# Moving a subtraction from GpSimd to VectorE, and two channel maxima from VectorE to ScalarE, in a fused convolution, attention and expert kernel

**Profile.** How to read it: one execution, slowest core, us unless ns; L and a number is a source line. 1 busy time by engine, 2 the same in 40 slices (tenths; PEclk the granted TensorE clock), 3 DMA queues, 4 the chain that set the end, 5 groups by cost and what they waited for, 6 DMA issues and landing times.

```text
span 787.0 us, 20792 instructions
## 1 busy us (share of the span) xinstructions
PE 635.9 (81%) x6748; PEld 499.6 (63%) x6748; DVE 577.8 (73%) x1756; ACT 495.6 (63%) x954; POOL 481.0 (61%) x488
## 2 busy tenths in 40 slices
PE   0157888888888888888879999996999999999644
PEld 0034555555555555455548888986899999999533
DVE  3335689999989999878865867884566576666677
ACT  0114567777877777767748878774777777777000
POOL 4000005766667777676765677777777777777750
PEclk9987799999989999989969999999899999999655
DMA  7842134655455555555226444445454444456998
GB/s 205 207 135 84 56 112 134 171 169 168 136 158 155 158 163 155 146 143 148 86 74 117 81 86 81 97 94 118 103 104 97 97 99 95 92 98 160 295 363 285
DMA packets 137297, 108.71 MB, mean 138 GB/s; under 512 B 98451, under 2 KB 119447, under 8 KB 137202
## 3 DMA queue, kind: packets, MB, share of 16 engines
q1 hardware_dynamic: 120290, 75.00, 38.0%
q0 software_dynamic: 13888, 26.03, 12.2%
q10 hardware_dynamic: 3024, 6.43, 2.3%
HBM read 45.26 MB, written 42.85 MB: 112 GB/s over the span
## 4 chain that ended last, share of the span: by engine, by line
PE 26%; DVE 24%; POOL 17%; issue 12%; ACT 9%; DMA 8%; SPq 4%; DVEq 0%; POOLq 0%; ACTq 0%
POOL expert_rows L568 13%; PE pair_d L822 7%; DVE st L1150 4%; POOL dispatched_rows L558 3%; DMA out<-seen_g 3%; PE pair_c L805 3%; ACT p_area L908 3%; PE pair_a L624 3%; PE pair_b L805 3%; DMA conv_planes<-conv_y 2%; DVE xb_x L1448 2%; DMA expert_rows<-conv_y,dest 2%; PE pair_c L678 1%; DVE p_area L1274 1%; PE pair_d L636 1%
## 5 line engine op out<-in xcount | busy, mean ns | idle before, releaser
L558 POOL DMA_INDIRECT dispatched_rows<-p_area,pos x224 | 217.3, 970 | 105.4 <-issue 72.6
L568 POOL DMA_INDIRECT expert_rows<-conv_y,dest x210 | 227.7, 1084 | 74.4 <-issue 60.7
L822 PE MATMUL pair_d<-w,xb_x 128*128 x2520 | 170.4, 221 | 0.1
L1007 ACT ACTIVATE xb_x<-seen_g 128x512 f16<-128x512 f32 x210 | 121.0, 626 | 59.0 <-PE pair_d L822 57.1
L822 PEld LDWEIGHTS pair_d<-w,xb_x 128*128 128x128 f16 x2520 | 154.1, 99 | 2.7 <-issue 0.2
L1448 DVE TENSOR_TENSOR xb_x<-seen_g,xb_x 128x512 f16<-128x512 f32 x210 | 135.7, 687 | 18.7 <-ACT xb_x L1007 18.2
L1464 DVE TENSOR_TENSOR conv_y<-pair_d,share 128x256 f32<-128x256 f32 x105 | 44.5, 423 | 67.3 <-PE pair_d L822 64.7
L542 POOL TENSOR_TENSOR conv_y<-conv_y 128x784 f16<-128x784 f32 x16 | 26.2, 1635 | 98.7 <-ACT conv_y L889 98.5
L624 PE MATMUL pair_a<-conv_y,p_area 128*32 128x392 f16 x1152 | 67.1, 377 | 23.8 <-DMA conv_y<-conv_planes 16.8
L805 PE MATMUL pair_b<-xrt,w 128*128 128x256 f16 x636 | 79.3, 275 | 0.8 <-DMA xrt<-dispatched_rows 0.8
L805 PE MATMUL pair_c<-xrt,w 128*128 128x256 f16 x624 | 78.6, 277 | 0.0
(11 more groups left out here) (234 smaller groups left out, 1113.6 us busy)
## 6 DMA issues: line engine op xcount, KB each, us to landing
conv_y<-conv_planes SPq DMA_DIRECT2D x64, 225.0 KB, 4.2
xb_x<-in_x SPq DMA_DIRECT2D x32, 392.0 KB, 4.6
p_area<-expert_rows SPq DMA_DIRECT2D x12, 784.0 KB, 15.9
conv_planes<-conv_y SPq DMA_DIRECT2D x32, 225.0 KB, 3.4
t_all<-p_area SPq DMA_DIRECT2D x16, 392.0 KB, 3.1
out<-seen_g ACTq DMA_DIRECT2D x16, 392.0 KB, 8.2
t_all<-in_L_ffn_W SPq DMA_DIRECT2D x16, 256.0 KB, 6.1
dispatched_rows<-p_area,pos POOLq DMA_INDIRECT x224
```

The source lines that it names most:

```text
L558: pool.indirect_dma_start(xs, bass.IndirectOffsetOnAxis(ap=pos[:, u, t, k:k + 1].bitcast(U32), axis=0), rows[:, u, t, :].bitcast(U32), Non ...
L568: pool.indirect_dma_start(ys, bass.IndirectOffsetOnAxis(ap=dest[:, place, slot, s:s + 1].bitcast(U32), axis=0), y[:, t % STORE_DEEP, s, :] ...
L822: last = T.matmul(dst, ghl[:, t % 2, gp, f * TILE + s * P:f * TILE + (s + 1) * P], w2[:, wp, bass.ds(w0 + f * P, P)], start=False, stop=(f ...
L1007: A.activation(ghl[:, t % 2, 0, h * 2 * TILE:(h + 1) * 2 * TILE], half_of(g, t, h), ACT.Copy).then_inc(S["g_hi_ready"], 1)
```

**Timings so far.**

| what | value |
|---|---|
| time, median of 3 runs | 784.76 us (783.88 to 799.83) |
| profiled execution, time | 788.84 us |
| profiled execution, span | 787.0 us |
| mean granted TensorE clock | 0.922 |
| busy PE / DVE / ACT / POOL | 635.9 / 577.8 / 495.6 / 481.0 us |
| chain that ended last, by engine | PE 26%, DVE 24%, POOL 17%, issue 12%, ACT 9%, DMA 8%, SPq 4% |

**Task.**

```python
def _prune(x, thresh):
    amax = jnp.max(jnp.abs(x), axis=(2, 3), keepdims=True)
    return jnp.where(amax < thresh, jnp.zeros_like(x), x)
h = conv3x3_depthwise(_gn(x)) + dw_b
h = _prune(relu(_bn(h)), 4.0)
h = conv1x1(h) + pw_b
h = _prune(relu(_bn(h)), 0.001)
x = x + h
t = _to_tokens(x)
t = t + attention(_ln_t(t))      # spikes of q, k, v; causal mask of scores > 0.1
t = t + experts(_ln_t(t))        # top 2 of 8, exact gelu
```

**Change tried.** GpSimd's subtraction for the low plane is taken out of its stream; VectorE makes the same subtraction right behind the sum of the attention (inside `route` where an image is being routed). The channel maxima on VectorE (`tensor_reduce` with max, then `is_ge` against the threshold) are replaced: ScalarE makes a second pass over each relu's output, relu(h - below), with `below` the largest float under the threshold, and its `accum_out` sums that over the channel; VectorE then only tests whether the sum is over zero. The output of that pass itself (`over_block`) is not used.

```diff
@@ constants
+BELOW_DW = 4.0 - 2.0 ** -22
+BELOW_PW = float(np.nextafter(np.float32(0.001), np.float32(0)))
-DW_THRESH, PW_THRESH = 4.0, 0.001
-DVE_STEPS = {"x": 4, "norm": 7, "z": 15}
+DVE_STEPS = {"x": 2, "norm": 7, "z": 15}
@@ buffers
+        below_block = sb("below_block", [P, 2], F32)
+        over_block = sb("over_block", [P, L], BF16)
@@ GpSimd, body
-                if step.image(0):
-                    i, _, u = step.image(0)
-                    gate("xhi_ready", i + 1)
-                    G.tensor_tensor(padx[:, 1, 1:1 + SIDE, 1:1 + SIDE], xn64[:, :].rearrange("p (h w) -> p h w", w=SIDE),
-                                    padx[:, 0, 1:1 + SIDE, 1:1 + SIDE], ALU.subtract).then_inc(S["xlo_ready"], 1)
@@ ScalarE, first_relu
+                if some(i):
+                    act.wait_ge(S["pwm_ready"], i)
+                act.wait_ge(S["h1_ready"], i + 1)
+                A.activation(over_block[:, :], h1[:, :], ACT.Relu, bias=below_block[:, 0:1], accum_out=gs[:, 24:25]).then_inc(S["h1_over"], 1)
@@ ScalarE, second_relu
+                act.wait_ge(S["h2_ready"], i + 1)
+                A.activation(over_block[:, :], h2[:, :], ACT.Relu, bias=below_block[:, 1:2], accum_out=gs[:, 26:27]).then_inc(S["h2_over"], 1)
@@ VectorE, mask_weights
-                dve.wait_ge(S["h1_ready"], i + 1)
+                dve.wait_ge(S["h1_over"], i + 1)
-                link(V.tensor_reduce(gs[:, 24:25], h1[:, :], AX.X, ALU.max))
-                link(V.tensor_scalar(gs[:, 25:26], gs[:, 24:25], DW_THRESH, None, ALU.is_ge))
+                link(V.tensor_scalar(gs[:, 25:26], gs[:, 24:25], 0.0, None, ALU.is_gt))
@@ VectorE, add_block
-                dve.wait_ge(S["h2_ready"], i + 1)
-                link(V.tensor_reduce(gs[:, 26:27], h2[:, :], AX.X, ALU.max))
-                link(V.tensor_scalar(gs[:, 27:28], gs[:, 26:27], PW_THRESH, None, ALU.is_ge))
+                dve.wait_ge(S["h2_over"], i + 1)
+                link(V.tensor_scalar(gs[:, 27:28], gs[:, 26:27], 0.0, None, ALU.is_gt))
@@ VectorE, new
+            def low_plane(i):
+                dve.wait_ge(S["xhi_ready"], i + 1)
+                V.tensor_tensor(padx[:, 1, 1:1 + SIDE, 1:1 + SIDE], xn64[:, :].rearrange("p (h w) -> p h w", w=SIDE),
+                                padx[:, 0, 1:1 + SIDE, 1:1 + SIDE], ALU.subtract).then_inc(S["xlo_ready"], 1)
@@ VectorE, route, and body where no image is routed
                 if att:
                     add_attention(*att)
+                if norm:
+                    low_plane(norm[0])
```

More of the change, by code:

```diff
@@ L20 @@
 from contextlib import ExitStack
+import numpy as np
 import concourse.bass as bass
@@ L76 @@
 PADS_AT = 44
-POOL_CONSTS = 31
+POOL_CONSTS = 33
 W_LOADS = 20
@@ L232, in build @@
             "x_loaded_0", "x_loaded_1", "again_0", "again_1", "gstat_ready", "gmean_ready", "gvar_ready", "xn_ready", "xhi_ready", "xlo_ready", "high_out", "plane_out", "stacked_0", "stacked_1", "tile_gate", "plane_gate", "conv_ready",
-            "h1_ready", "pwm_ready", "pw_ready", "h2_ready", "x1_ready",
+            "h1_ready", "h1_over", "h2_over", "pwm_ready", "pw_ready", "h2_ready", "x1_ready",
             "stats1_ready", "stats2_ready", "var_ready", "root_ready", "norm_ready",
@@ L497, in _ @@
             const(G.memset(below_qk[:], -BELOW_QK))
+            const(G.memset(below_block[:, 0:1], -BELOW_DW))
+            const(G.memset(below_block[:, 1:2], -BELOW_PW))
             const(G.memset(b2[:], 0.0))
@@ L1184, in mask_weights @@
                 link = Chain("dve_x", DVE_STEPS["x"] * i)
-                dve.wait_ge(S["h1_ready"], i + 1)
+                dve.wait_ge(S["h1_over"], i + 1)
                 if some(i):
                     dve.wait_ge(S["pw_ready"], i)
-                link(V.tensor_reduce(gs[:, 24:25], h1[:, :], AX.X, ALU.max))
-                link(V.tensor_scalar(gs[:, 25:26], gs[:, 24:25], DW_THRESH, None, ALU.is_ge))
+                link(V.tensor_scalar(gs[:, 25:26], gs[:, 24:25], 0.0, None, ALU.is_gt))
                 V.tensor_scalar(pw_masked[:], w_t[:, 3, :], gs[:, 25:26], None, ALU.mult).then_inc(S["pwm_ready"], 1)
             def add_block(i, j, u):
-                link = Chain("dve_x", DVE_STEPS["x"] * i + 2)
-                dve.wait_ge(S["h2_ready"], i + 1)
-                link(V.tensor_reduce(gs[:, 26:27], h2[:, :], AX.X, ALU.max))
-                link(V.tensor_scalar(gs[:, 27:28], gs[:, 26:27], PW_THRESH, None, ALU.is_ge))
-                assert link.n + 2 == DVE_STEPS["x"], link.n
+                link = Chain("dve_x", DVE_STEPS["x"] * i + 1)
+                dve.wait_ge(S["h2_over"], i + 1)
+                link(V.tensor_scalar(gs[:, 27:28], gs[:, 26:27], 0.0, None, ALU.is_gt))
+                assert link.n + 1 == DVE_STEPS["x"], link.n
                 dve.wait_ge(S[f"again_{u}"], 16 * j + 16)
@@ L1234, in take_logits, with route @@
                 V.tensor_copy(rt[:, 10, :], pair[0:TT, LOGITS:LOGITS + NT * E]).then_inc(S["logit_read"], 1)
-            def route(i, j, u, following, att):
+            def route(i, j, u, following, att, norm):
                 link = Chain("dve_z", DVE_STEPS["z"] * i)
@@ L1313, in body @@
                 if moe:
-                    z_link = route(*moe, following, att)
+                    z_link = route(*moe, following, att, norm)
                 else:
@@ L1483, in _ @@
                     if t == at + 4:
-                        z_link = route(i, i // 2, i % 2, None, None)
+                        z_link = route(i, i // 2, i % 2, None, None, None)
                     if t == at + 9:
```

**Forecast.** VectorE was taken as full in the image loop, its in-order stream carrying the chain. Plain steps at +0.5 us and steps converting weights at about -0.1 us gave +3 us over the loop: 788 us, between 771 and 799.

**After the run.** The edit cost 2.4% of the run time.

The kernel after the change takes 804.42 us (median of 10 runs, 800.76 to 812.5); before it is 786.38 us (10 runs of both sittings, 783.88 to 799.83). The ratio is 1.0238, with a 95% interval from 1.0193 to 1.0284: slower by 18 us, and whether by more than 2% the interval leaves open. Ratios leave out slow runs, those over 1.5% above the fastest of the same kernel; one such run of the kernel after, 817.17 us, is left out of its median too. The forecast was 788 us, from 771 to 799.

What follows compares the result with a forecast made beforehand.

Steps and rivals of the forecast that it cites:

- The freed VectorE: Image loop, VectorE: disturbance of 1.7 us and two reductions of 0.97 us go, low plane adds 0.95; gains some 2.7 us a step.
- That the relief would not reach the end of a plain step: Plain step of the image loop: ScalarE's passes +1.0 and +0.6 us, VectorE's earlier end -1.1, sum +0.5 us.
- The prediction said 0.6: Second pass on ScalarE delays query and key thresholds by 1.0 us; about 0.6 us shows after idle time before the score tile.
- The 1.1 us that it set against the passes: Score tiles, which had waited for VectorE's group variance: its earlier end gives back about 1.1 us a step.
- The step that failed: Steps that also convert weights, where the overlap had delayed the channel mask: change of about -0.1 us each.
- The way to the other side: ScalarE's passes fall mostly into idle time; about 1.2 us reaches the end of 14 steps: 768 us; faster by over 2%: 0.15.

**Why the prediction was wrong.**

The forecast was 788 us (771 to 799), no change within 2%; the kernel took 804.42 us, 2.4% longer than before. The main cause lies in four steps of the image loop, those that convert expert weights while an image is being routed. There both passes added to ScalarE (relu(h - below), whose sum replaces a channel maximum) stand in full on the chain, 8.0 us in all. And the second of them lengthens TensorE's wait for ScalarE's query threshold from between 1.5 and 1.8 us to 2.8 us; behind that wait the granted clock falls from 2.4 to 1.2 GHz, which costs 10.3 us in all. With the passes alone, and the low plane's subtraction left on GpSimd, the kernel took 807.5 us. With that subtraction alone moved to VectorE it took 773.85 us. With the second pass alone taken out of the changed kernel, and VectorE's maximum in its place, it took 783.99 us.

**The freed VectorE: right in its sizes, not in every step.** The prediction took 1.7 us a step for the end of GpSimd's disturbance, 0.97 us for each reduction and 0.95 us for the low plane (GpSimd's subtraction, moved to VectorE). Measured: VectorE's subtraction of the rows no longer takes up to 2.85 us but 1.08 to 1.09, and the low plane takes 0.98 us. But only 4 of the 16 row subtractions had been disturbed, all in steps without weights; in the four steps with weights each took 1.08 us before the change too. The Trainium skill (SBUF — State Buffer, section "SBUF: two separate sides") says that VectorE and GpSimd share one pair of ports as an exclusive lock: of an instruction of VectorE with two SBUF inputs and one of GpSimd that reads SBUF, the one that starts first has the pair for its whole length and the other is blocked in full. The trace agrees in the length: in one plain step the row subtraction took 2.80 us, which is 1.08 plus about the 1.63 us of GpSimd's instruction. It does not show the order: the instruction that was lengthened is the one shown to start first, at 254.16 against 254.37 us.

**That the relief would not reach the end of a plain step: right in the main.** The prediction put a plain step at +0.5 us; it is 20.98 us against 20.74. The freed time turned into waiting for ScalarE. VectorE in a plain step after the change:

```profile
291.42 1.09 DVE L1287 TENSOR_TENSOR p_area<-p_area 112x896 f16<-112x896 f32 x1 [0.84 <-ACT p_area L945]
294.18 0.15 DVE L1201 TENSOR_SCALAR gs<-gs 128x1 f32<-128x1 f32 x1 [1.68 <-ACT over_block L911]
```

0.84 and 1.68 us of idle time make 2.5 us, nearly all of the 2.7 that it gained. ScalarE, seen in the same step, keeps its idle time ahead of the second relu, as foretold, and what it had ahead of the first score tile shrinks from 1.23 to 0.69 us:

```profile
292.07 1.00 ACT L908 ACTIVATE conv_y<-pair_d,bn 128x784 f32<-128x784 f32 x1 [0.69 <-PE pair_d L637]
...
296.45 0.82 ACT L934 ACTIVATE seen_g<-pair_a 112x784 bf16<-112x784 f32 x1 [0.69 <-PE pair_a L699]
```

Of the second pass's 1.04 us this leaves 0.50 to show. The prediction said 0.6, though the idle 1.23 us and the 0.5 us of TensorE that it gave for it leave only 0.3. The 1.1 us that it set against the passes, for score tiles that had waited for VectorE's group variance, had no row behind it but was right: in a plain step before the change TensorE waited 1.09 us for that variance, and in the step after it no longer waits there.

```profile
280.40 0.46 PE L698 MATMUL pair_c<-p_area 128*112 128x512 bf16 x2 [1.09 <-DVE gs L1143]
```

With the passes and the low plane on VectorE a plain step takes 20.98 us, with the passes and the low plane on GpSimd 20.9 to 21.5; without them, and with the low plane on VectorE, it takes 20.00.

**The step that failed: the steps with weights, put at -0.1 us each.** The four of them measured +18.3 us together, 4.6 us each. Two terms were missing.

First, the plain cost. Such a step has no slack on ScalarE ahead of the second relu, as the weight conversions fill it, and the first product of the next step waits for the thresholds. So the slack ahead of the first score tile absorbs nothing either. The relu and the first score tile on ScalarE, before the change, and the score tile where the passes are there and the clock held (TensorE's wait filled):

```profile
166.15 0.99 ACT L903 ACTIVATE conv_y<-pair_d,bn 128x784 f32<-128x784 f32 x1
172.68 0.82 ACT L927 ACTIVATE seen_g<-pair_a 112x784 bf16<-112x784 f32 x1 [3.93 <-PE pair_a L698]
```

```profile
178.07 0.82 ACT L942 ACTIVATE seen_g<-pair_a 112x784 bf16<-112x784 f32 x1 [3.93 <-PE pair_a L700]
```

The relu follows without idle time, and the idle 3.93 us are the same in both. Both passes of 1.04 us show in full: +2.0 us in the one step whose clock held (22.31 to 24.28 us). The prediction had set against this that GpSimd delayed the channel mask in these steps. It did so in one of the four, where the masking took 2.02 us instead of 0.286 and the step 22.77 us where the others took 22.1 to 22.3. The first term makes 8.0 us over the four steps (97.3 with the clock held, 89.3 before).

Second, the clock. Three of the four steps ran with the granted clock at 0.88, 0.88 and 0.76 of full speed and took 27.4 to 28.3 us. With the wait filled by seven products that nobody reads, and every other instruction left in place, all four took 24.3 to 24.4 us at clock 1.00, and the kernel 795.18 us, 9.2 us less; the same products in the kernel before changed nothing (0.9987, 0.9939 to 1.0035). The Trainium skill (TensorE: Matmul & The Clock Gate, section "HAM oscillation — how this bites in real kernels") tells of matrix products that start at half clock again because TensorE waited, there for DMA, between two bursts. The trace agrees that the clock falls behind a wait: seven transposes of 0.95 us take 1.72 behind the wait of 2.84 us. But the products directly behind that wait still took the 1.10 us that they take at full clock.

The two terms make 8.0 + 10.3 = 18.3 us over the four steps, read from the traces. The rest of the two profiled executions differs by -2.6 us in sum (span 802.7 against 787.0), and the medians differ by 18.0 us.

**The way to the other side** (ScalarE absorbs the passes, 768 us) was not met. The half of the change that needs no pass reached 773.85 us.

What stays open is what decides in which step the clock falls. These counts are each from one execution. With waits of 1.5 to 1.8 us it fell in none of the four steps before the change, in none with the low plane alone, in none with the second pass put behind the thresholds, and in one of four with the first pass only, in an execution 10 us above that kernel's median. With waits of 2.8 us it fell in three of four after the change and in four of four with the passes alone; behind the wait of 2.61 us just ahead of the four steps it fell in neither. It also fell elsewhere: the step right behind the four ran at 0.85 before the change and at 1.00 after. No run varied the wait by itself in small steps.

**What to carry to other kernels.**

A pass moved to an engine that looks a third idle can cost its full length in a step in which that engine's instructions follow each other without a gap and the next engine waits for them; cost it in each kind of step, not only in the plain one. Then follow it one engine further: where TensorE waits for the moved work, ask how long it will now stand still, because the loss at half clock (3 us a step here) can exceed the work added (2 us). Two changes made together should be timed apart: here one half gave 1.6%, the other took 2.3%, and together they showed only the loss, as the gain of the first half (12.5 us alone) shrank to 3 us beside the second.

**What the runs showed of the hardware.**

- The granted clock fell behind short waits of TensorE: after 2.84 us in the steps with weights, and after 1.34 us in a plain step of the kernel whose second pass stood behind the thresholds. In the kernel after it stayed down for some 7 us in two steps and 13.6 us in a third, although TensorE was busy nearly all of that time: in the step of 27.6 us the stretch from 176.6 to 183.0 us has 6.31 us busy at a mean clock of 0.59.

```profile
176.60:183.00 6.40, 6.31 (x29) 5.43 (x30) 2.15 (x11) 0.25 (x1) 4.88 (x6) 0.59 0.35 110
```

- A sum read out of an activation is an instruction of its own, 0.19 us long. It partly overlaps the pass of 0.95 us, so that both take 1.04 us, where the high-plane copy of the same size takes 0.86.
